# A fused attention and expert layer: the expert stage between two steps of the attention, its outputs read back during the last two

### What is the reference?

```python
def reference(...):
    x = src                                       # (8, 1024, 128): 8 batches
    xn = _layernorm(x)
    return x + attn(xn) + ffn(xn)

def attn(xn):                                     # linear attention, 16 heads of 8
    a = xn + linear_attention(layer_norm(xn)) @ out_w + out_b       # kf.T @ v over a batch
    h = gelu(layer_norm(a) @ w1 + b1)             # 128 -> 512
    return a + h @ w2 + b2

def ffn(xn):                                      # 8 experts, the best 2 of each token
    weights, sel = top_k(xn @ gate_w, k=2); weights = softmax(weights)
    y = dense_2[e] @ swiglu(dense_1[e] @ xn)      # 128 -> 2*256 -> 128, for each e in sel
    return sum_k weights[k] * y[sel[k]]
```

### What does the change do?

Steps -1 to 5 of the attention run first, then the 71 expert tiles, then steps 6 and 7 (`MID` = 6). The read-back is issued when the last output scatter has landed, for batches 0 to 6 at once and for batch 7 when step 6 has used that batch's `xn_rows`, over which one of the two read-back arrays lies. GpSimd adds the two arrays of a batch (`sum_y`), and VectorE adds that sum to `x_all` (`add_y`): batches 0 and 1 in step 6, 2 to 7 in step 7 ahead of its `add_ff`. The last batch is stored in two halves. Rings are moved to buffers that steps 6 and 7 don't need across the experts: the third group of row buffers from `qf` to `x1`, the output rows from `kf` to `bb`, `w2_ring` from `vv` to space of its own (in the memory of the former `aT_all`); and waits are changed to match. The diff, with little context:

```diff
@@ -53,2 +53,3 @@
     RX, RW, RS, RT, RY, AHEAD = 9, 4, 3, 3, 4, 2
+    MID = NBATCH - 2
     NB = 4
@@ -154,2 +155,3 @@
 
+        w2_ring = sb("w2_ring", [P, RW, W2G])
         w1_split = sb("w1_split", [P, RS, 2, H2], F32R)
@@ -158,3 +160,3 @@
         hs = sb("hs", [P, 2, 2 * MT])
-        assert RS * 2 * H2 + RT * 2 * MT + 2 * 2 * 2 * MT <= NT * P
+        assert RW * W2G + RS * 2 * H2 + RT * 2 * MT + 2 * 2 * 2 * MT <= NT * P
 
@@ -163,8 +165,6 @@
               for flat in (eq[:, :, :].rearrange("p a n -> p (a n)"), ek[:, :, :, :].rearrange("p a t d -> p (a t d)"),
-                           qf[:, :, :].rearrange("p a n -> p (a n)"))
+                           x1[:, :, :, :].rearrange("p a t d -> p (a t d)"))
               for u in range(RX // 3)]
-        w2_ring = vv[:, :, :, :].rearrange("p a t d -> p (a t d)")[:, 0:RW * W2G].rearrange("p (u f) -> p u f", u=RW)
         sg = ysb[:, :, :, :].rearrange("p a t d -> p a (t d)")
-        yo = kf[:, :, :, :].rearrange("p a t d -> p (a t d)")[:, 0:RY * 2 * D]\
-            .rearrange("p (u t d) -> p u t d", u=RY, t=2)
+        yo = bb[:, :, :, :].rearrange("p a t d -> p (a t d)").rearrange("p (u t d) -> p u t d", u=RY, t=2)
         br_ring = yTs[:, :, :].rearrange("p a n -> p (a n)")[:, 0:RW * ROWB // 2].bitcast(BF16)\
@@ -238,6 +238,4 @@
             sp.wait_ge(s("aT_split"), NG)
-            sp.wait_ge(s("y_mm_done"), NG)
             sp.wait_ge(s("c_ring"), 1)
             sp.wait_ge(s("qf_ready"), NG)
-            sp.wait_ge(s("kf_ready"), NG)
 
@@ -258,2 +256,6 @@
                         sp.wait_ge(list_dma[q], list_count(q, LISTS))
+                if n == RX // 3:
+                    sp.wait_ge(s("kf_ready"), NG)
+                if n == 2 * RX // 3:
+                    sp.wait_ge(s("x1_added"), MID + 1)
                 if n >= RX:
@@ -292,12 +294,24 @@
                 sp.dma_start(yc[k][:, b * TPB:(b + 1) * TPB, :], ye_v[k, :, b]).then_inc(y_in[k][b], 16)
-            sp.wait_ge(s("res_done"), NG)
             for q in range(4):
                 sp.wait_ge(back_dma[q], 16 * ((NM - q // 2 + 1) // 2))
-            for b in range(NBATCH):
+            sp.wait_ge(s("x1_ready"), 2 * MID + 2)
+            for b in range(NBATCH - 1):
                 for k in range(2):
                     load_y(k, b)
-            for b in range(NBATCH):
-                sp.wait_ge(s("comb_done"), b + 1)
+
+            def store(b):
+                sp.wait_ge(s("sum_done"), b + 1)
                 sp.dma_start(out_v[:, b], x_all[:, b * TPB:(b + 1) * TPB, :]).then_inc(s("out_dma"), 16)
-            sp.wait_ge(s("out_dma"), 16 * NBATCH)
+            for b in range(2):
+                store(b)
+            sp.wait_ge(s("x1_ready"), NG)
+            for k in range(2):
+                load_y(k, NBATCH - 1)
+            for b in range(2, NBATCH - 1):
+                store(b)
+            for h in range(2):
+                sp.wait_ge(s("res_done"), NG - 1 + h)
+                c = (NG - 2 + h) * GT
+                sp.dma_start(out_v[:, NBATCH - 1, h * GT:(h + 1) * GT], x_all[:, c:c + GT, :]).then_inc(s("out_dma"), 16)
+            sp.wait_ge(s("out_dma"), 16 * (NBATCH + 1))
 
@@ -382,3 +396,3 @@
 
-            pool.wait_ge(s("o_done"), NG)
+            pool.wait_ge(s("o_done"), 2 * MID + 2)
             g.memset(br_ring[:, :, :], 0.0).then_inc(s("c_ring"), 1)
@@ -395,2 +409,10 @@
 
+            def sum_y(b):
+                for k in range(2):
+                    pool.wait_ge(y_in[k][b], 16)
+                y0 = yc[0][:, b * TPB:(b + 1) * TPB, :]
+                g.tensor_tensor(y0, y0, yc[1][:, b * TPB:(b + 1) * TPB, :], ALU.add).then_inc(s("pair_done"), 1)
+            for b in range(NBATCH):
+                sum_y(b)
+
         @block.scalar
@@ -527,3 +549,3 @@
             totals_copy(1)
-            for b in range(-1, NBATCH):
+            for b in range(-1, MID):
                 act_step(b, b >= 0, b + 1 < NBATCH, b + 2 < NBATCH)
@@ -567,2 +589,4 @@
                     swish(n)
+                else:
+                    a.activation(warm[:, 0:1], cols[:, 0:1], ACT.Gelu)
                 if n >= 1:
@@ -573,2 +597,5 @@
 
+            for b in range(MID, NBATCH):
+                act_step(b, True, b + 1 < NBATCH, False)
+
         @block.vector
@@ -895,2 +922,8 @@
 
+            def add_y(b, after):
+                dve.wait_ge(s("pair_done"), b + 1)
+                dve.wait_ge(*after)
+                xb = x_all[:, b * TPB:(b + 1) * TPB, :]
+                v.tensor_tensor(xb, xb, yc[0][:, b * TPB:(b + 1) * TPB, :], ALU.add).then_inc(s("sum_done"), 1)
+
             def dve_step(b, ff, att, proj, more):
@@ -901,4 +934,14 @@
                         divide(b + 1, h)
+                if b == NBATCH - 1:
+                    for y in range(2, b):
+                        add_y(y, (s("res_done"), 2 * y + 2))
+                    add_y(b, (s("x1_added"), b + 1))
+                    dve.wait_ge(s("sum_done"), NBATCH)
                 if ff:
                     add_ff(b, 0)
+                if b == MID:
+                    for y in range(2):
+                        add_y(y, (s("res_done"), 2 * y + 2))
+                    for q in range(4):
+                        dve.wait_ge(back_dma[q], 16 * ((NM - q // 2 + 1) // 2))
                 if proj:
@@ -964,11 +1007,4 @@
 
-            def combine(b):
-                dve.wait_ge(y_in[0][b], 16)
-                xb = x_all[:, b * TPB:(b + 1) * TPB, :]
-                v.tensor_tensor(xb, xb, yc[0][:, b * TPB:(b + 1) * TPB, :], ALU.add).then_inc(s("comb_half"), 1)
-                dve.wait_ge(s("comb_half"), b + 1)
-                dve.wait_ge(y_in[1][b], 16)
-                v.tensor_tensor(xb, xb, yc[1][:, b * TPB:(b + 1) * TPB, :], ALU.add).then_inc(s("comb_done"), 1)
-            for b in range(NBATCH):
-                combine(b)
+            for b in range(MID, NBATCH):
+                dve_step(b, True, b + 1 < NBATCH, False, None)
 
@@ -1102,2 +1138,4 @@
                         free_wait(pe, s("gelu_done"), gi * NF + f - 1)
+                        if b == MID and h == 0 and f == 1:
+                            pe.wait_ge(s("y_ready"), NM)
                     for i, (w_, x_) in enumerate(PARTS):
@@ -1185,2 +1223,4 @@
             def rows_up(n):
+                if n == 0:
+                    pe.wait_ge(s("kf_ready"), NG - 1)
                 pe.wait_ge(rows_in[n % RX], 16 * (n // RX + 1))
@@ -1196,2 +1236,4 @@
                 pe.wait_ge(s("xT_split"), n + 1)
+                if n == 0:
+                    pe.wait_ge(s("kf_ready"), NG)
                 free_wait(pe, s("sg_ready"), n - 1)
@@ -1202,5 +1244,7 @@
                 last.then_inc(s("g_done"), 1)
-                free_wait(pe, s("vm_ready"), n - 1)
+                if n == 0:
+                    pe.wait_ge(s("qf_ready"), NG)
                 if n == 1:
-                    pe.wait_ge(s("res_done"), NG)
+                    pe.wait_ge(s("res_done"), 2 * MID)
+                free_wait(pe, s("vm_ready"), n - 1)
                 for f in range(2):
@@ -1216,2 +1260,4 @@
                 pe.wait_ge(s("hs_ready"), n + 1)
+                if n == 0:
+                    pe.wait_ge(s("bT_split"), 2 * MID + 2)
                 free_wait(pe, s("y_ready"), n - 1)
@@ -1235,2 +1281,8 @@
 
+            pe.wait_ge(s("hs_ready"), NM)
+            pe.wait_ge(s("sg_ready"), NM)
+            pe.wait_ge(s("xT_split"), NM)
+            for b in range(MID, NBATCH):
+                pe_step(b, True, b + 1 < NBATCH, False)
+
 
```

More of the change, by code:

```diff
@@ L1202, in expert_up @@
                 last.then_inc(s("g_done"), 1)
+                if n == 0:
+                    pe.wait_ge(s("qf_ready"), NG)
+                if n == 1:
+                    pe.wait_ge(s("res_done"), 2 * MID)
                 free_wait(pe, s("vm_ready"), n - 1)
-                if n == 1:
-                    pe.wait_ge(s("res_done"), NG)
                 for f in range(2):
```

### What does the profiler show before the change?

One profiled execution on the slowest core, in us unless ns is written; L12 is line 12 of the kernel. 1 busy time (PEld: TensorE's weight loads), 2 busy tenths in 40 slices (PEclk: granted clock), 3 DMA queues, 4 the chain that ended last, 5 costly groups with the idle time before them and its releaser, 6 DMA issues. The chain is left out here.

```text
span 562.6 us, 11712 instructions
## 1 busy us (share of the span) xinstructions
PE 469.3 (83%) x3581; PEld 428.7 (76%) x3581; DVE 407.6 (72%) x1044; ACT 326.3 (58%) x733; POOL 341.7 (61%) x330
## 2 busy tenths in 40 slices
PE   2777556999999999999978999999999999999000
PEld 2566455988888888888867999999999999999000
DVE  6995999697767675858372777777777788777193
ACT  2888423566666665656524767777777777776000
POOL 8462057777767777775000577878788787787300
PEclk9988788999999999999989999999999999999655
DMA  8300001111111111111042576868778687774398
GB/s 263 105 2 0 1 30 54 53 55 53 56 43 55 54 54 49 55 55 44 2 123 52 154 206 200 256 198 237 220 215 229 189 256 213 223 224 117 127 411 358
DMA packets 46551, 74.42 MB, mean 132 GB/s; under 512 B 9325, under 2 KB 28793, under 8 KB 46490
## 3 DMA queue, kind: packets, MB, share of 16 engines
q1 hardware_dynamic: 37338, 55.53, 32.8%
q0 software_dynamic: 9152, 18.15, 9.3%
HBM read 51.17 MB, written 23.39 MB: 133 GB/s over the span
## 5 line engine op out<-in xcount | busy, mean ns | idle before, releaser
L363 POOL DMA_INDIRECT expert_rows<-xn_rows,slot_u x128 | 127.6, 997 | 66.1 <-issue 37.8
L391 POOL DMA_INDIRECT expert_out<-kf,eq x48 | 57.0, 1187 | 46.8 <-ACT kf L557 30.9
L1220 PE MATMUL banks<-vv,hs 128*128 128x128 f32 x568 | 82.9, 282 | 0.5 <-DVE hs L952 0.5
L939 DVE TENSOR_TENSOR w_split<-ew_ring,w_split 128x512 fp32r<-128x512 f32 x71 | 49.2, 693 | 39.8 <-ACT w_split L540 38.4
L1220 PEld LDWEIGHTS banks<-vv,hs 128*128 128x128 f32 x568 | 75.3, 193 | 1.6 <-DVE hs L952 0.7
L1208 PE MATMUL banks<-xT_p,w_split 128*128 128x256 f32 x426 | 70.7, 294 | 0.0
L1200 PE MATMUL banks<-xT_p,w_split 128*128 128x256 f32 x426 | 68.0, 295 | 2.5 <-DVE xT_p L933 2.5
L391 POOL DMA_INDIRECT expert_out<-kf,ek x48 | 56.9, 1186 | 14.7 <-issue 13.8
L391 POOL DMA_INDIRECT expert_out<-kf,qf x46 | 53.8, 1170 | 14.1 <-issue 12.6
L1208 PEld LDWEIGHTS banks<-xT_p,w_split 128*128 128x128 f32 x426 | 61.0, 192 | 0.0
L546 ACT ACTIVATE ysb<-banks,vv 128x256 f32<-128x256 f32 x142 | 59.9, 483 | 1.8 <-PE banks L1200 1.6
(11 more groups left out here) (210 smaller groups left out, 945.2 us busy)
## 6 DMA issues: line engine op xcount, KB each, us to landing
ew_ring<-in_ew SPq DMA_DIRECT2D x71, 256.0 KB
vv<-in_ew2g SPq DMA_DIRECT2D x71, 129.0 KB
x_all<-in_src SPq DMA_DIRECT2D x8, 512.0 KB, 4.4
aT_all<-expert_out SPq DMA_DIRECT2D x8, 512.0 KB, 9.6
xn_rows<-expert_out SPq DMA_DIRECT2D x8, 512.0 KB, 10.4
out<-x_all SPq DMA_DIRECT2D x8, 512.0 KB, 13.4
eq<-expert_rows SPq DMA_DIRECT2D x24, 132.0 KB
ek<-expert_rows SPq DMA_DIRECT2D x24, 132.0 KB, 2.8
```

The source lines that it names most:

```text
L363: g.indirect_dma_start(xs, bass.IndirectOffsetOnAxis(ap=index, axis=0), src, None)\
L391: g.indirect_dma_start(ye, bass.IndirectOffsetOnAxis(ap=xg[n % RX][:, t, D:D + 1].bitcast(U32), axis=0), yo[:, n % RY, t, :], None, bounds ...
L939: v.tensor_tensor(w1_split[:, n % RS, 1, :], ew_ring[:, n % RW, :], w1_split[:, n % RS, 0, :], ALU.subtract).then_inc(s("w1_low"), 1)
L1220: mm(banks[:, 6 + n % 2, t * D:(t + 1) * D], hs[:, n % 2, c * MT + t * P:c * MT + (t + 1) * P], w2_ring[:, u, c * D:(c + 1) * D], start=(c ...
```

### What were the times without the change?

| what | before |
|---|---|
| device time, median of 3 runs (lowest, highest) | 562.34 us (562.2, 564.07) |
| the profiled execution: own time, span | 564.33 us, 562.6 us |
| TensorE matmul busy, share of the span | 469.3 us, 83% |
| VectorE, ScalarE, GpSimd busy | 407.6, 326.3, 341.7 us |
| HBM traffic | 51.17 MB read, 23.39 MB written |
| issue of a 512 KB store of `out` to its landing, median | 13.4 us |
| issue of a 512 KB read-back of `expert_out` to its landing, median | 9.6 us (k=0), 10.4 us (k=1) |

### What happened to the run time?

The edit saved 2.4% of the run time.

| what | before | after |
|---|---|---|
| device time, median of 4 runs (lowest, highest) | 562.67 us (562.2, 564.07) | 549.31 us (547.97, 550.88) |
| ratio, 95% interval | | 0.9759 [0.9728, 0.9791] |
| the profiled execution: own time, span | 564.33, 562.6 us | 549.24, 547.0 us |
| TensorE, VectorE, ScalarE, GpSimd busy | 469.3, 407.6, 326.3, 341.7 us | 471.9, 406.6, 327.0, 359.6 us |
| 512 KB store of `out`, issue to landing, median | 13.4 us | 3.2 us |

The kernel is 2.4% faster, 13.4 us; the forecast was 537 us, and its range ended at 547.

What follows compares the result with a forecast made beforehand. TensorE was taken to bound two long stretches but not the 40.7 us tail; 562.3 - 40.7 (tail) + 6.5 + 2 (cold start, clock) + 2 (VectorE order) + 5 (exposed end) = 537 us, 530 to 547 in 8 of 10.

Steps and rivals of the forecast that it cites:

- the tail is hidden: Last 40.7 us, where expert outputs are scattered, read back, added and stored: vanishes under 41.8 us of attention work, -40.7 us.
- the cold start of the experts: Between attention and experts: TensorE idles about 8 us awaiting first weights, not 1.7, +6.5 us; perhaps +2 for lower clock.
- the exposed end: At the kernel's end: the last add and a half-size store stand exposed, +5 us.
- GpSimd's sum "costs nothing more": In the overlapped tail: if GpSimd's sum takes up to 2.9 us a batch, the loads pace it, with no added cost.
- "+2" for VectorE's order: VectorE in the last two steps: sums of the first two batches, awaiting loads, stand ahead of batch 7's norm, +2 us.
- slower case: Overlapped tail: TensorE at lower clock throughout, its 37.5 us nearly doubling, GpSimd's 5 us sums holding VectorE; near 572 us; slower 0.03.

### Why was the prediction wrong?

**The main cause of what was measured.** The change hides the tail of 40.7 us in which TensorE idled, and gives back 25.1 of it (by the spans, 562.6 and 547.0 us). 13.0 of that stand in the two last attention steps, which took 55.5 us where they had taken 42.4, and come from GpSimd's sums, put on an idle engine. Those VectorE instructions that begin while a sum of 2.36 us runs and take both inputs from SBUF, or are a `tensor_scalar` from SBUF to SBUF, stand until it ends; the norm of batch 7, the chain on which TensorE waits, is mostly made of such. With the sums cut from 1024 columns to 8, at the same place and with the same waits, those steps took 42.4 us again, and the kernel 537.5 us in place of 549.3.

The 13.0 us, from the rows of the changed kernel: by the unrounded starts the norm begins 5.3 us late; it takes 5.0 us longer to the first transposes, and three of its steps that stood beside sums account for that (1.66, 2.31 and 1.59 us in place of 0.17 each); and 2.7 us come behind the first transposes, of which 2.2 are one more step that was stopped (2.49 us in place of 0.34). Of the late start, 2.1 us are the second add, stopped by a sum (3.37 us in place of 1.22), 0.8 a sum that VectorE's first add stopped (3.17 in place of 2.36), and about 2.4, an estimate, the plain length of the sum that the second add had to wait for. So some 10 us are one engine stopping the other, about 2.4 a sum that stands in the chain, and 0.5 stays open; no run takes the first two apart. What the stopping alone can do is shown with the adds put behind the norm and the sums whole: the norm started on time and took 19.2 us in place of 8.2.

**Right: the tail is hidden.** The prediction took off 40.7 us for it, and the trace shows TensorE idle for 3.1 us at the end.

**Right: the cold start of the experts.** It gave +6.5 us for the first weights, which now wait for GpSimd's memset, and +2 for a lower clock. The gap between the attention and the first expert product went from 1.7 to 9.0 us, +7.3. The experts then ran 5.1 us at a granted clock of 0.50, the 1.2 GHz level (the first six products took 1.62 us, 0.95 in the kernel before), and their stage took 215.3 us in place of 213.5, +1.8.

**Roughly right: the exposed end.** +5 us were given for the last add and the half-size store; they took 3.1 (0.7 and 2.4).

**Wrong: GpSimd's sum "costs nothing more".** This is the step that failed. The prediction priced the sum by its length: up to 2.9 us a batch, the read-back would pace it. Its length is indeed 2.36 us, and the read-back does pace it. But it was counted as work beside VectorE's, and it excludes VectorE's: a term put at nothing cost some 10 us.

**About right in size: "+2" for VectorE's order.** The reason given was that two adds that wait for the read-back stand ahead of the norm. With the sums cut to 8 columns and those adds in their places, the norm started 16.5 us into the two steps, as it did before the change (16.4): the wait for the read-back cost nothing. It is the whole sum between the read-back and the second add that makes the order cost, by the estimate above 2.4 us. Putting the norm ahead of those adds, sums whole, gained nothing clear: the kernel took 548.7 us.

The prediction's slower case had sums of 5 us each that "hold VectorE", and TensorE at its lower clock for the whole overlapped tail. The holding was the mechanism, but a sum of 2.36 us is enough for it: it stopped five VectorE instructions in the changed kernel. The clock did fall, to 0.50 from 515.6 to 532.0 us, after TensorE had idled from 510.3; TensorE had 5.8 us of work in that time.

**The sum, as spans:** 562.6 - 40.7 + 7.3 + 1.8 + 13.0 + 3.1 = 547.1; the span is 547.0.

**A page that bears on it.** The Trainium skill, "SBUF — State Buffer", section "Who interferes with whom", says that GpSimd shares a pair of SBUF ports with VectorE, that a VectorE instruction with two SBUF inputs contends with a GpSimd instruction that reads SBUF, and that the one that starts later "fully blocks" until the other is through. By that rule the prediction would have had to give the sums a cost; the traces agree: with the adds put behind the norm, an instruction on 8 columns with two SBUF inputs, which takes 0.17 us alone, took 2.34 us beside a sum of 2.34 us, and in the changed kernel one that read PSUM and a single SBUF tensor kept its 0.69 us inside a sum.

**Was the second half of the change worth it?** With the experts moved and the read-back hidden, but VectorE adding both arrays itself, the kernel took 546.2 us, 3.1 less than with GpSimd's sums, by intervals that don't overlap (0.9681 [0.9649, 0.9714] against 0.9759 [0.9728, 0.9791]). Each ratio is to the kernel before as it ran beside that version. The placement brought the whole gain. It is not all that could be had: in that version twelve adds stand ahead of a feed-forward add that TensorE needs, and it waits 6.0 us for it. An order that puts that add first was not tried.

### What carries over to other kernels?

Work moved to an idle engine is free only if it doesn't take what the busy one needs: before giving GpSimd an elementwise operation on SBUF, list which VectorE instructions will run beside it, and where the critical chain is made of those with two SBUF inputs, count up to its whole length for each GpSimd instruction that falls into the chain. In the kernel with the adds put behind the norm, six sums of 2.35 us stretched a chain by 11.0 us. In a trace, compare the ends: a short instruction that ends with another engine's long one was stopped by it, though both rows call it busy. And when a tail is hidden under a stretch of dependent steps, the sum is not the longer of the two but the dependent chain, priced with what now runs beside it.

### What did the runs show of the hardware?

- The exclusion works both ways. In the changed kernel the sum that began at 504.41, while VectorE's add of 1.22 us from 504.14 was running, took 3.17 us in place of 2.36.
- Which VectorE instructions were stopped: operations on two SBUF tensors (`tensor_tensor`, `scalar_tensor_tensor`), and also `tensor_scalar` from SBUF to SBUF (0.17 us became 2.31, and one of the eight 0.34 us steps that write the normalized rows became 2.49). The batch statistics (0.87 us for four), though they too go from SBUF to SBUF, and what read PSUM and one SBUF tensor (0.69 us) were not.
- The read-back itself didn't slow VectorE: with the sums cut to 8 columns the norm, under the same transfers, took 8.2 us as it had with no read-back at all.
- A GpSimd add of two 128x1024 f32 tensors took 2.36 us, 1.9 times VectorE's 1.22.
